# A graph network on one core: VectorE's own steps in the edge passes ordered by drains in place of a counted semaphore

**Profiler page.** One profiled execution on the slowest core, in us unless ns is written; L12 is line 12 of the kernel. 1 busy time (PEld: TensorE's weight loads), 2 busy tenths in 40 slices (PEclk: granted clock), 3 DMA queues, 4 the chain that ended last, 5 costly groups with the idle time before them and its releaser, 6 DMA issues. The chain is left out here.

```text
span 8496.7 us, 106565 instructions
## 1 busy us (share of the span) xinstructions
PE 3438.2 (40%) x18282; PEld 3031.7 (36%) x18283; DVE 3577.2 (42%) x13132; ACT 2246.2 (26%) x6884; POOL 5883.4 (69%) x6182
## 2 busy tenths in 40 slices
PE   5444443444434344434333354454542333323333
PEld 4234443444434344434332342333322333322223
DVE  7455553455533555433333355777751111111111
ACT  0212222322223222223222233555532222200000
POOL 0467777577776777766777746777747777677777
PEclk9566666666667666667666677777756666666666
DMA  0322222122221222211222213333322222122222
GB/s 21 94 49 54 54 54 55 41 53 54 53 55 43 52 53 54 54 48 49 54 54 54 55 43 107 105 105 105 105 70 54 55 57 55 52 55 58 55 55 55
DMA packets 374251, 509.71 MB, mean 60 GB/s; under 512 B 217568, under 2 KB 259556, under 8 KB 373796
## 3 DMA queue, kind: packets, MB, share of 16 engines
q0 software_dynamic: 212288, 464.41, 20.5%
q1 hardware_dynamic: 149854, 38.28, 2.1%
q10 hardware_dynamic: 11978, 5.55, 0.3%
HBM read 458.78 MB, written 49.00 MB: 60 GB/s over the span
## 5 line engine op out<-in xcount | busy, mean ns | idle before, releaser
L1626 POOL DMA_INDIRECT rows<-table_d,meta x3200 | 3031.7, 947 | 1012.1 <-issue 890.7
L1686 PE MATMUL ps_total<-weighted_rows,ident 128*128 128x129 f32 (+1 forms) x8000 | 1742.0, 398 | 2484.7 <-ACT weighted_rows L1709 2000.9
L1686 PEld LDWEIGHTS ps_total<-weighted_rows,ident 128*128 128x128 f32 x8000 | 1560.5, 275 | 2660.7 <-issue 2547.0
L1828 DVE SCALAR_TENSOR_TENSOR prod<-rows,q_rows 128x129 f32<-128x129 f32 x3200 | 929.4, 294 | 2115.7 <-DMA rows<-table_d,meta 1581.7
L1268 POOL DMA_INDIRECT tile_rows<-rows_d,tile_halves x833 | 790.6, 949 | 265.6 <-issue 253.2
L1268 POOL DMA_INDIRECT tile_rows<-table_d,tile_halves x833 | 787.7, 946 | 265.3 <-issue 253.5
L1709 ACT ACTIVATE weighted_rows<-rows,power 128x129 f32<-128x129 f32 x3200 | 959.6, 389 | 6.5
L1626 POOL DMA_INDIRECT rows<-pairs_d,meta x800 | 774.2, 968 | 257.8 <-issue 243.1
L1703 ACT ACTIVATE power<-expo 128x17 f32<-128x17 f32 x200 | 43.6, 218 | 3016.0 <-DVEq L1861 3016.0
L1277 DVE TENSOR_TENSOR sums<-sums,tile_sums 128x129 f32<-128x129 f32 x98 | 28.4, 290 | 1726.9 <-PE tile_sums L1471 1726.9
L1471 PE MATMUL tile_sums<-tile_wide,sums 128*128 128x129 f32 x1666 | 302.4, 364 | 765.9 <-ACT tile_wide L1408 765.9
(11 more groups left out here) (572 smaller groups left out, 5116.8 us busy)
## 6 DMA issues: line engine op xcount, KB each, us to landing
rows<-table_d,meta POOLq DMA_INDIRECT x3200, 2.5
tile_rows<-table_d,tile_halves POOLq DMA_INDIRECT x833, 2.5
tile_rows<-rows_d,tile_halves POOLq DMA_INDIRECT x833, 2.5
rows<-pairs_d,meta POOLq DMA_INDIRECT x800, 2.7
meta<-list_in_d SPq DMA_DIRECT2D x250, 32.0 KB
words<-words_in_d SPq DMA_DIRECT2D x250, 0.0 KB
resets<-resets_in_d SPq DMA_DIRECT2D x250, 8.0 KB
table_d<-em_h ACTq DMA_DIRECT2D x7, 448.0 KB, 3.4
```

Of the source, the lines that this page charges most:

```text
L1626: pool.indirect_dma_start(rows[q][:, j, 0:width], None, table_d, bass.IndirectOffsetOnAxis(meta[q][:, j, number:number + 1], 0)).then_inc( ...
L1686: mm = pe.matmul(total[:, q, ds(part, 1), 0:W].rearrange("p a w -> p (a w)"), k.ident[:], wide[:, j % WS, :], start=False, stop=True, skip ...
L1828: own(dve.scalar_tensor_tensor(prod[:, j, :], rows[q][:, j, :], -1.0, asked, ALU.mult, ALU.mult, accum_out=score[:, j, :]))
```

**Starting point.**

- time, median of 3 runs: 8496.49 us (8495.21 to 8498.91)
- the profiled execution: 8498.24 us, span 8496.7 us
- GpSimd (POOL) busy: 5883.4 us, 69%
- VectorE (DVE) busy: 3577.2 us, 42%
- TensorE (PE) busy: 3438.2 us, 40%
- ScalarE (ACT) busy: 2246.2 us, 26%
- 2000 to 2040 us, a pass with the sort: POOL, DVE busy: 30.25 us, 23.18 us
- 5200 to 5500 us, the pass with heads: POOL, DVE busy: 228.28 us, 211.93 us

**Reference program.**

```python
for l in range(N_LAYERS):                     # 4
    Q = h @ WQ[l] + bQ[l]; K = h @ WK[l] + bK[l]; V = h @ WV[l] + bV[l]
    scores = jnp.sum(Q[dst] * K[src], axis=-1) * scale
    seg_max = jax.ops.segment_max(scores, dst, num_segments=n)
    e = jnp.exp(scores - seg_max[dst])
    seg_sum = jax.ops.segment_sum(e, dst, num_segments=n)
    attn = e / seg_sum[dst]
    messages = jax.ops.segment_sum(attn[:, None] * V[src], dst, num_segments=n)
    h = _layernorm(h + messages @ WO[l] + bO[l], ln_g[l], ln_b[l])
...
# second layer, for each of two relations r, per head
score = jnp.sum(q_dst * k_r[src], axis=-1) * p_rel[r] * scale
e = jnp.where(mask[:, None], jnp.exp(score - m[dst]), 0.0)
out = out + jax.ops.segment_sum(v_r[src] * (e / den[dst]), dst, num_segments=n)
```

**Modification.** A class `Drains` stands in for `Steps` on VectorE in the loop of `edge_pass`, and in the sums behind the loop. A step gets no increment; a wait becomes a drain of VectorE, whatever it waited for. The semaphores "own" and "sorted" and the counts that belonged to them go. The steps of the sort use the same object. Nothing else changes: `Steps` stays in the other stages.

```diff
+class Drains:
+    def __init__(self, engine):
+        self.engine = engine
+
+    def __call__(self, instruction):
+        return instruction
+
+    def wait(self, back=0):
+        self.engine.drain()
...
-        m = open_stage(nc, s, ["own", "listed0", "listed1", ...
+        m = open_stage(nc, s, ["listed0", "listed1", ...
...
-        PER = {"attend": S + 8, "heads": S + 15}[mode]
...
                         for q in range(2):
-                            own = Steps(dve, m["own"], i * (2 * PER + 1) + q * PER)
-                            if q == 0:
-                                sown = Steps(dve, m["sorted"], i * SORT_STEPS)
+                            own = Drains(dve)
                             dve.wait_ge(listed[q], i * 48 + 48)
...
                                 if sorting and j % 2 == 1:
-                                    sort_step(sown, i, layer * ((TURNS - 1) * SC) + i * SC, q * B + j // 2)
+                                    sort_step(own, i, layer * ((TURNS - 1) * SC) + i * SC, q * B + j // 2)
...
                     ended = dve.value_load(sched[0:1, ds(e, 1)], min_val=1, max_val=EPOCH)
-                    own = Steps(dve, m["own"], ended * (2 * PER + 1))
+                    own = Drains(dve)
```

More of the change, by code:

```diff
@@ L954 @@
 TURNS = 18
-SORT_STEPS = 17
 SCOL = NCH + 3 * SC
@@ L1499, in edge_pass @@
     with ExitStack() as s:
-        m = open_stage(nc, s, ["own", "listed0", "listed1", "read0", "read1", "scored", "powered", "weighted", "routed", "summed",
-                               "block_summed", "sum_taken", "passed", "dve_passed", "pe_passed", "fetched", "sorted", "totals", "before",
+        m = open_stage(nc, s, ["listed0", "listed1", "read0", "read1", "scored", "powered", "weighted", "routed", "summed",
+                               "block_summed", "sum_taken", "passed", "dve_passed", "pe_passed", "fetched", "totals", "before",
                                "spread", "placed", "evicted", "scattered"]
@@ L1883, in body @@
                                                       ).then_inc(m["weighted"], 1)
-                            assert own.n == PER + q, (own.n, PER)
-                        assert not sorting or sown.n == SORT_STEPS, sown.n
                     turns(dve, body)
                     ended = dve.value_load(sched[0:1, ds(e, 1)], min_val=1, max_val=EPOCH)
-                    own = Steps(dve, m["own"], ended * (2 * PER + 1))
+                    own = Drains(dve)
                     if mode == "heads":
```

**Predicted.** The prediction took GpSimd's back-to-back indirect gathers to bound the five edge passes. From 8496.5 us it added 0 for the gathers and about -1 for the tails, giving 8496 us, range 8488 to 8504.

**After the run.** Run time stayed within half a per cent, up by 0.24%.

The changed kernel takes 8518.48 us (median of 20 runs, 8510.58 to 8523.42) against 8496.67 us for the kernel before (20 runs, 8495.21 to 8500.40). The ratio is 1.0024, 95% interval 1.0017 to 1.0031: 22 us slower, and outside the forecast range of 8488 to 8504 us. The changed kernel's runs also spread over 13 us where the old one's spread over 5 us.

What follows compares the result with a forecast made beforehand.

Steps and rivals of the forecast that it cites:

- slower by over 0.2%: The whole kernel: one of three outcomes, given chance 0.05, against 0.90 for within 0.2% and 0.05 for faster.
- GpSimd's row of gathers sets the time of the edge passes: Five passes over the edges: indirect gathers issued one after another take 5075.8 us of the span, idle time in front included.
- VectorE has over 11 us of slack: Closing steps of a row group: weighting ends 11.7 us before gathers refill the buffer, so losing a microsecond would go unseen.
- + 0: Gathers of the five edge passes: the change was to add 0 us to the 8496.5 us.
- nobody waits for VectorE: Inside an edge pass: GpSimd doesn't wait for VectorE, its pauses being nearly all at most 0.3 us.
- for steps long done: Row products in passes that also sort: drains replace long-met waits; VectorE, busy 23.18 us of 40, catches up.
- The strongest way to a slower end: Gathers of the edge passes: sensitive to VectorE, each of 4000 dearer by 10 ns with drains, kernel 8536 us; slower 0.05.
- If drains made each gather dearer: The condition in the forecast's slower case: drains add 10 ns to each of the 4000 gathers, giving 8536 us.
- the ends of the passes give back about 1 us: After each pass's last gather: ten ordered steps in five passes give back or cost 1 to 3 us, entered as -1.

**Why the prediction was wrong.**

The forecast was 8496 us, no change, with slower by over 0.2% at 5 in 100. Measured: 8518.48 us, ratio 1.0024.

- **That GpSimd's row of gathers sets the time of the edge passes: right.** The span grew by 20.0 us and the busy time of the 4000 gathers by 19.9 us (3031.7 to 3038.1 and 774.2 to 787.7).
- **That VectorE has over 11 us of slack, so a later chain can't be seen through a semaphore: right.** The buffer of a group is free 11.4 us before GpSimd refills it, and behind the first gather of each pass no pause of GpSimd's grew beyond 0.3 us.
- **That the gathers therefore cost "+ 0" in the sum: this is the step that failed.** It took "nobody waits for VectorE" to mean "VectorE's timing doesn't matter". The main cause of the slower kernel is that the drains bring VectorE's steps later, and with that steps that read two operands from SBUF come to lie otherwise across the starts of gathers. A gather that starts under such a step is held until about 125 ns before the step's end (236 ns for one step). The holds (what gathers of over 960 ns take beyond 945 ns) grew from 29.6 to 49.6 us over all 4000 gathers, the whole 20 us: in the pass with heads from 17.9 to 31.3 us, in the attention passes from 11.6 to 18.3 us, there by the sort's multiplication (1.7 to 10.1 us). A step that had waited for the one just before it came 40 ns later (a gap of 74 ns in place of 34); one whose old wait had long been met came some 160 ns later (75 to 83 ns behind the step in front, in place of 83 to 84 ns ahead of its recorded end). The forecast had named these waits "for steps long done" and put them at nothing, since VectorE catches up. Removing the second SBUF operand from nearly all steps of the pass with heads brought its gathers from 774.2 to 756.6 us with the counted wait, and with drains to 763.0 us, with 4.9 of the 5.0 us still held beside the one step left with two.
- **The strongest way to a slower end, gathers made dearer by what VectorE does beside them: the right mechanism, weighed too low.** It was priced at 10 ns a gather, 8536 us; measured were 5 ns a gather (19.9 us / 4000), but unevenly: 2 ns in the attention passes, 17 ns in the pass with heads. The signs stood in the trace of before: 338 gathers of over 960 ns, 295 of them with such a step beside them. An engine's operation that now and then takes longer than its own median on the critical path, with the same kind of neighbour nearly each time, deserved more than 5 in 100 once the change moves that neighbour.
- **"If drains made each gather dearer": the drain isn't what does it.** With no drain at all and five idle increments in its place in each chain of the pass with heads, the kernel was as slow as with drains there (ratio 1.0019 both, gathers 788.3 and 788.0 us). With all the drains and 232 ns more delay in each chain of that pass it came back to 0.9996 of the kernel before, its gathers at 761.7 us. With the sort alone on the counted wait again, the gathers of the attention passes went back to 3029.2 us.
- **That the ends of the passes give back about 1 us: not borne out, and too small to matter.** From the last gather of a pass to VectorE's last step the five passes take 83.1 us together before and 84.1 us after, 1.0 us more; two traces with the same drains there differ by 1.3 us. A range of 16 us had room for this, not for the holds.

The Trainium skill, "SBUF — State Buffer", section "Who interferes with whom", says that a VectorE instruction with two SBUF inputs contends with a GpSimd instruction that reads SBUF. The Trainium skill, "SBUF — State Buffer", section "Summary: rules for kernel authors", says that of the two the one that comes second is blocked until the other is done. The traces agree in the main: the gather reads its row numbers from `meta` in SBUF, and with one operand of those steps in PSUM no gather took over 1026 ns. Who came first can be read from the records only to some tens of nanoseconds. In the eight traces, `neg<-neg_upto,neg` held all 23 gathers that it began 0 to 10 ns after; the step with the masks, the sort's multiplication, `kept<-sums,power` and `breaks_and_powers<-power` held none of the 125 gathers that they began up to 30 ns ahead of. All 443 gathers that one of the five began 50 ns or more ahead of, and outlasted by more than its own lead (145 ns, or 250 for the masks' step), were held. And the gather gets in before the step's recorded end, 125 ns or, for the step with the masks, 236 ns. That a PSUM operand frees the gather is also shown by the two scans of the chain, which run beside gathers of 0.94 and 0.95 us.

What stays open lies in the row products, which make the larger part (8.4 to 19.3 us in the pass with heads). They follow each other with recorded times that overlap by some 80 ns. Most gathers get in after the first of them, but one gather before the change and 21 after it waited on to the last product of a run, 0.95 and 12.3 us together. These few make 11.4 of the 13.4 us by which the holds of the pass with heads grew. One of them, in the changed kernel:

```profile
5305.30 1.50 DVE L1840 TENSOR_TENSOR src_store<-rows,q_rows 128x128 f32<-128x128 f32 x7
...
5305.84 1.78 POOL L1637 DMA_INDIRECT rows<-pairs_d,meta  x1 [0.30 <-issue]
```

That gather was held for 0.83 us, to 0.13 us before the end of the run of seven products at 5306.80. That products hold gathers is shown by the kernels without their second SBUF operand. That the long waits hang on the moment is shown by the kernel with 232 ns more delay, which has none of them, and by the one with increments and no drain, which has 21. Why one gather gets in after the first product and another only after the last wasn't settled.

**What to carry to other kernels.**

When GpSimd issues indirect DMAs back to back on the critical path, VectorE can cost time without anyone waiting for it: list the gathers that take longer than the median and look which VectorE step covers their start. Take the second SBUF operand out of such steps (into PSUM) or place them just behind a gather's start; in the pass with heads the first was worth 17.6 us of 774 and the second 26 us of 788, of which 14 came from the row products behind the moved steps and had not been forecast. Look above all at runs of such steps without a pause: one gather can wait through the whole rest of a run. A small change of an engine's pace off the critical path is then a draw, better or worse by how its steps fall on the other engine's period, so a difference of 0.2% says little of the edit itself.

**What the runs showed of the hardware.**

- A drain between two dependent VectorE steps cost 40 ns more than a counted wait on the engine's own semaphore (median gap 74 ns against 34), although the increments and the register arithmetic fall away. Where the counted wait had long been met the drain cost 158 to 167 ns more (median gap 75 and 83 ns against -83 and -84). Steps with no wait between them overlapped by 80 ns in the records.
- One increment of a semaphore behind a counted wait widened the gap to VectorE's next step from 34 to 146 ns (at one place, with a gap of 225 ns, to 318); three behind a drain widened it from 75 to 307 ns.
- An indirect DMA of 128 rows took GpSimd 944 to 949 ns (medians) where nothing held it, and up to 1777 ns in the changed kernel, and 2276 ns in the one with the sort's counted waits back, with a run of VectorE steps of two SBUF operands across its start.
- In three sets of runs the same kernel before took 8496.67, 8508.24 and 8502.55 us (20, 31 and 19 runs; the last two sets on different chips), a difference up to half as large as the effect studied here; only ratios within one set carried the comparison.
